# The subtractions that split dt and dt*u into bf16 parts, on GpSimd instead of VectorE

## The diff under test

The four subtractions of a split go from VectorE's program to GpSimd's, which makes the first two after the output product of a segment's step 0 and the other two after that of step 1; the split of segment 0 stands ahead of its loop. SyncE issues the twelve transfers of dt*u's rows ahead of the twelve of dt's.

```diff
-                for a in range(2):
+                for a in (1, 0):
                     for part, rows in enumerate((at(1 + a, seg), rest[a][0], rest[a][1])):
                         for j in range(NJ):
                             sp.dma_start(stack[seg % 2][a][DB * part:DB * part + DB, j],
...
+            def split_first(seg):
+                if seg % B == 0:
+                    pool.wait_ge(s("dt_ready"), seg // B + 1)
+                if seg:
+                    pool.wait_ge(s(f"stack_in{(seg - 1) % 2}"), STACKED * ((seg - 1) // 2 + 1))
+                else:
+                    pool.wait_ge(s("xc_ps"), NPAIR * NG)
+                    pool.wait_ge(s("z_ps"), NPAIR * NG)
+                for a in range(2):
+                    nc.gpsimd.tensor_tensor(rest[a][0], at(1 + a, seg), high(at(1 + a, seg)), ALU.subtract).then_inc(s("rest_mid"), 1)
+            def split_second(seg):
+                pool.wait_ge(s("rest_mid"), 2 * (seg + 1))
+                for a in range(2):
+                    ins = nc.gpsimd.tensor_tensor(rest[a][1], rest[a][0], high(rest[a][0]), ALU.subtract)
+                ins.then_inc(s("rest_ready"), 1)
+            split_first(0)
+            split_second(0)
             pool.wait_ge(s("dt_ready"), NG)
             pool.wait_ge(s("b_ev"), NPAIR * NG)
             for t in range(NSEG * NSTEP):
                 if t % 4 == 0:
                     input_term(t + 3)
                 output_term(t)
+                if t % NSTEP == 0 and t // NSTEP < NSEG - 1:
+                    split_first(t // NSTEP + 1)
+                if t % NSTEP == 1 and t // NSTEP < NSEG - 1:
+                    split_second(t // NSTEP + 1)
...
-            def split(seg):
...
-                    if u == 1:
-                        split(0)
...
-                if t % NSTEP == 2 and t // NSTEP < NSEG - 1:
-                    split(t // NSTEP + 1)
```

## The computation

```python
u = jax.nn.silu(xconv)
dbc = jnp.einsum('bld,ed->ble', u, W_xproj)
...
dt = jax.nn.softplus(jnp.einsum('blr,dr->bld', dt_lo, W_dt) + b_dt)
A = -jnp.exp(A_log)
def step(h, t):
    dt_t, B_t, C_t, u_t = t
    h = h * jnp.exp(dt_t[:, :, None] * A) + (dt_t * u_t)[:, :, None] * B_t[:, None, :]
    y = jnp.einsum('bds,bs->bd', h, C_t)
    return (h, y)
```

## Baseline

| | |
|---|---|
| median of 3 runs | 1202.66 us (1198.1 to 1206.92) |
| profiled execution, its own time | 1200.51 us |
| profiled execution, span | 1198.7 us |
| TensorE busy | 883.5 us (74%) |
| VectorE busy | 839.6 us (70%) |
| ScalarE busy | 528.2 us (44%) |
| GpSimd busy | 522.8 us (44%) |
| chain that ended last, by engine | VectorE 37%, TensorE 36%, issue 12% |
| chain that ended last, largest lines | L1524 15%, L1508 6%; L1489 2% |

### One profiled run, no edit

The page is one execution under the profiler, slowest core; times in us unless marked ns, Lnnn a source line. Parts: engine busy times, 40 slices in busy tenths (PEclk is TensorE's granted clock), DMA queues, the critical chain, the costliest instruction groups (busy, mean ns, idle before and its releaser), DMA issues.

```text
span 1198.7 us, 10951 instructions
## 1 busy us (share of the span) xinstructions
PE 883.5 (74%) x3525; PEld 398.4 (33%) x3525; DVE 839.6 (70%) x1082; ACT 528.2 (44%) x1022; POOL 522.8 (44%) x309
## 2 busy tenths in 40 slices
PE   4586065486956999795487788678778778878787
PEld 3243033464934566453111111111111111113366
DVE  0133989876543222305999999999999999996466
ACT  0247140146352444556555455455445444444631
POOL 0000655840010000000298888788778778884100
PEclk8798578667656999998666555755655665567987
DMA  9900000330100000001011101101100110100001
GB/s 215 168 0 1 0 0 0 78 77 0 54 1 0 1 1 0 1 1 36 13 29 39 27 12 38 38 11 29 39 20 18 38 31 8 39 1 0 1 10 30
DMA packets 28246, 33.05 MB, mean 28 GB/s; under 512 B 10142, under 2 KB 27550, under 8 KB 27678
## 3 DMA queue, kind: packets, MB, share of 16 engines
q1 hardware_dynamic: 28190, 32.36, 12.1%
HBM read 17.57 MB, written 1.20 MB: 16 GB/s over the span
## 4 chain that ended last, share of the span: by engine, by line
DVE 37%; PE 36%; issue 12%; ACT 8%; SPq 2%; POOL 2%; DMA 2%; DVEq 0%; ACTq 0%; POOLq 0%
DVE pair_arrays L1524 15%; DVE pair_arrays L1508 6%; PE PS L576 3%; PE PS L585 3%; PE PS L735 2%; DVE pair_arrays L1489 2%; PE PS L601 2%; ACT pair_arrays L882 2%; PE PS L717 2%; PE PS L512 2%; PE PS L827 2%; PE PS L707 2%; DMA big<-in_x 2%; DVE pair_arrays L1342 2%; SPq L360 2%
## 5 line engine op out<-in xcount | busy, mean ns | idle before, releaser
L1225 POOL TENSOR_TENSOR pair_arrays<-pair_arrays 128x736 f32<-128x736 f32 x192 | 336.4, 1756 | 91.5 <-DVE pair_arrays L1524 90.7
L882 ACT ACTIVATE PS<-PS,A_negative 128x368 f32<-128x368 f32 x384 | 191.3, 538 | 149.8 <-PE PS L717 149.3
L1524 DVE TENSOR_TENSOR_SCAN pair_arrays<-PS,scan_carry,pair_arrays 128x368 f32<-128x368 f32 x256 | 236.4, 965 | 0.2
L1233 POOL TENSOR_TENSOR pair_arrays<-pair_arrays,token_weights 128x736 f32<-128x736 f32 x48 | 83.8, 1745 | 197.4 <-DVE big L1476 197.4
L1508 DVE TENSOR_TENSOR pair_arrays<-pair_arrays,PS 128x736 f32<-128x736 f32 x144 | 129.1, 896 | 8.7 <-PE PS L707 8.7
L735 PE MATMUL PS<-pair_arrays,weights 128*32 128x368 f32 x768 | 131.5, 765 | 1.4 <-POOL pair_arrays L1225 1.4
L1187 POOL TENSOR_TENSOR big<-pair_arrays 128x1104 f32<-128x1104 f32 (+15 forms) x32 | 60.7, 1916 | 154.1 <-DVE pair_arrays L1296 118.4
L1524 DVE TENSOR_TENSOR_SCAN pair_arrays<-PS,pair_arrays 128x368 f32<-128x368 f32 x128 | 110.7, 906 | 1.9 <-ACT PS L882 1.8
L707 PE MATMUL PS<-spread_rows,token_weights 96*128 96x368 bf16 x192 | 70.8, 466 | 37.8 <-DVE pair_arrays L1508 24.4
L717 PE MATMUL PS<-spread_rows,token_weights 96*128 96x368 bf16 x192 | 72.0, 473 | 28.7 <-DVE pair_arrays L1524 27.0
L717 PE MATMUL PS<-pair_arrays,token_weights 96*128 96x368 bf16 x192 | 72.9, 478 | 26.9 <-DVE pair_arrays L1524 25.2
(11 more groups left out here) (192 smaller groups left out, 1402.7 us busy)
## 6 DMA issues: line engine op xcount, KB each, us to landing
big<-in_x SPq DMA_DIRECT2D x8, 1024.0 KB, 20.2
big<-decay_rows SPq DMA_DIRECT2D x4, 1104.0 KB, 15.4
spread_rows<-pair_arrays SPq DMA_DIRECT2D x96, 46.0 KB, 1.9
pair_arrays<-pair_arrays SPq DMA_DIRECT2D x96, 46.0 KB, 1.9
spread_rows<-big SPq DMA_DIRECT2D x48, 46.0 KB, 1.9
pair_arrays<-big SPq DMA_DIRECT2D x48, 46.0 KB, 1.9
weights<-in_wts SPq DMA_DIRECT2D x1, 2204.0 KB, 24.7
big<-in_wexp SPq DMA_DIRECT2D x1, 1536.0 KB, 7.4
```

Of the source, the lines that this page charges most:

```text
L882: return nc.scalar.activation(o, i, fn, **kw)
L1225: nc.gpsimd.tensor_tensor(hcbuf[t % NRING], hbuf[t % NRING], c4(seg).unsqueeze(1).to_broadcast([128, 2, G]), ALU.mult).then_inc(s("hc_read ...
L1233: nc.gpsimd.tensor_tensor(bx[t % NRING], b4(t // NSTEP).unsqueeze(1).to_broadcast([128, 2, G]), moved, ALU.mult).then_inc(s("bx_ready"), 1)
L1524: nc.vector.tensor_tensor_scan(hbuf[t % NRING][:, h, :], PS[:, 4 + 2 * (t % 2) + h, 0:G], bx[t % NRING][:, h, :], carry[:, a:a + 1] if k e ...
```

## Expected

VectorE was taken to bound the scan loop; with its 3.7 us of subtractions moved to GpSimd and 0.8 us of waits allowed, a segment falls from 42.5 to about 39.6 us, 32 us in eleven: 1171 us, range 1157 to 1190.

## Measured

The edit saved 3.5% of the run time.

| | before | after |
|---|---|---|
| median | 1200.38 us (1196.56 to 1206.92, 4 runs) | 1158.99 us (1158.26 to 1159.34, 4 runs) |
| profiled execution, span | 1198.7 us | 1156.5 us |
| VectorE busy | 839.6 us | 799.4 us |
| GpSimd busy | 522.8 us | 553.7 us |
| GpSimd idle ahead of its output products | 91.5 us | 24.0 us |

After is 0.9649 of before, with a 95% interval of 0.9603 to 0.9695: 41.4 us less by the medians, 38.8 of which are the scan loop's in the two traces.

The account below looks back on a forecast made before the run.

Parts of the forecast that it names:

- VectorE sets the pace: Scan loop: VectorE's groups have almost no idle time ahead of them, 0.2 us before 256 scans.
- 3.7 us a segment, 41 us in eleven: Scan loop: VectorE time for four subtractions, 2 x 1.35 + 1.00 us a segment, all taken off VectorE.
- 0.88 us for a subtraction on GpSimd: Scan loop: estimate from half the elements of GpSimd's products; 3.5 us for four, 38.6 us of GpSimd a segment.
- 0.8 us a segment for waits between two full engines: First steps of a segment: GpSimd falls behind, TensorE and VectorE wait now and then; 0.8 us allowed.
- 39.6 us for a segment: Scan loop: forecast segment length after the change, 2.9 us less than before.
- the 42.5 of the forecast: Scan loop before: segment length in us, from ten segments between splits at 591.06 and 1015.7 us.
- Nothing for segment 0: Segment 0's split: no gain counted for moving it, since VectorE stood idle 6.85 us soon after.
- The new order of the transfers gains nothing: SyncE's transfers: no gain from the new order, since the reader waits for all 24 of a segment.
- The way to a slower kernel: GpSimd's strided 2-byte subtractions take 2.4 us each, segment 45.5 us, time 1235 us; slower by over 1%: chance 0.05.
- 32 us forecast: Scan loop: total gain claimed, 2.9 us a segment in eleven segments.

## Afterwards

### Why the prediction was right

The time was forecast at 1171 us, with 1157 to 1190 as the range, and came to 1158.99 us. The main cause is the one forecast: in the scan loop VectorE was busy nearly without a gap (495.8 of 509.7 us), the four subtractions of each segment held it up, and GpSimd does them in time in which it used to wait for VectorE. The loop became 38.8 us shorter, from 509.7 to 470.9 us.

- "VectorE sets the pace" held, before and after: its scans with a carry waited 0.2 us in all before and 0.4 us after.
- "3.7 us a segment, 41 us in eleven", the time that the subtractions take from VectorE, was close: their rows add up to 39.6 us in the loop. What the prediction didn't see is what this time was. It was of two kinds. The first is a wait. With the split left on VectorE, but as products of the same shape with one input read from PSUM instead of SBUF, and one scan earlier in the program, the loop took 491.6 us: 18.1 us of the 38.8 were VectorE waiting for GpSimd inside its own instructions. The other 20.7 us were work: the four instructions of a segment without that wait take 21.6 us in eleven segments, and some 0.8 us of that were lost again, as said below. With two SBUF inputs again, in the very place where the PSUM form stood, the loop took 501.7 us; there the first two subtractions of the segments were 8.0 us shorter in all than before, with less of a GpSimd product left to wait for, and the loop was 8.0 us shorter too.
- "0.88 us for a subtraction on GpSimd" was a little high: 0.80 us, all 24 first subtractions between 788 and 807 ns. With 35.1 us of products that makes 38.3 us of GpSimd's time a segment, not 38.6.
- "0.8 us a segment for waits between two full engines", 8.8 us in eleven, is the term that was mis-sized; it came to 0.8 us in all. Without the 39.6 us of subtractions the loop before would take 470.1 us, and the loop after took 470.9. From the first pair in the loop at 584.73 us to the last at 973.79 lie ten segments of 38.9 us, where the forecast had 39.6 us for a segment. (Before, a segment took 42.4 us from first pair to first pair; the 42.5 of the forecast ran to the second instruction of the last pair.) With GpSimd's subtractions cut from 368 to 8 columns, 26 us less work for it, the loop took the same 470.9 us. GpSimd falls behind after the split and catches up within the segment, and the buffers of four steps were enough for that.
- "Nothing for segment 0" missed 1.0 us: from that group's product dt*u to the loop's first product with B it took 549.5 to 585.1 us before and 544.8 to 579.4 after, 34.6 instead of 35.6.
- "The new order of the transfers gains nothing" held: with the old order back the kernel took 1157.3 us.
- The way to a slower kernel, 2.4 us for a subtraction whose input is strided and of 2 bytes, didn't come: 0.80 us. No run shows the 2.4.

So of the 12 us by which the forecast was high, 6.8 are the loop (32 us forecast, 38.8 measured), 1.0 is segment 0, and 2.3 are the starting point, 1202.66 us then and 1200.38 with one more run; the other 2 can't be assigned. The difference of the medians, 41.4 us, is known only to between 36.6 and 47.7 us by its interval, and the time lies 2 us above the lower end of the range: that it fell inside was partly luck. Between the two profiled executions 42.2 us lie: 38.8 in the loop, 1.0 in segment 0, 4.7 ahead of the first split, in code that the change doesn't touch, and 2.3 the other way behind the loop, where the same code took 103.9 us before and 106.2 after.

### What to carry to other kernels

When an engine that is hardly ever idle sets the pace and its neighbour waits for it, work of the pacing engine is worth its full time there, and can be nearly free on the neighbour, as long as the buffers between the two hold the neighbour's lag. Look at the spread of one shape's durations before pricing it: here 517 to 2079 ns for the same instruction was a wait that the profile books as busy time. Here an instruction of VectorE that ran beside GpSimd was kept out of that wait by taking one of its inputs from PSUM; where the operand can't lie there, moving the instruction to GpSimd takes both the wait and the work off VectorE.

### What the runs showed of the hardware

A VectorE subtraction with two inputs from SBUF was held up while GpSimd worked on a product: the first pair took 2.5 to 2.8 us in all eleven segments of the loop before, against 0.99 us with GpSimd idle, and ended 0.40 us after GpSimd's product in the two places looked at here (718.15 against 717.75 us, and 593.57 against 593.17). It goes the other way too: GpSimd's product that began at 591.22 us, 0.16 us after such a subtraction, took 1.95 us instead of 1.74. Its row in the timeline of before:

```profile
591.22 1.95 POOL L1225 TENSOR_TENSOR pair_arrays<-pair_arrays 128x736 f32<-128x736 f32 x1 [0.72 <-DVE pair_arrays L1524]
```

VectorE instructions with one input from PSUM were untouched: all 44 products from PSUM took 530 to 539 ns, those beside a running GpSimd product among them, and the scans 964 ns after, with GpSimd busier, against 965 ns before. The idle time ahead of the first subtractions is 0.0 us, so nothing in that column shows the wait; it stands in the duration.

The Trainium skill has this, on the page "SBUF — State Buffer", section "Who interferes with whom": "A DVE instruction with two SBUF inputs contends with a GpSimd instruction that reads SBUF" (DVE is VectorE), and the contention is an exclusive lock on a pair of ports that the two engines share. The traces here agree, with the 2.09 us of a pair with two SBUF inputs against 0.98 us with one, and the 10.1 us between the loops of the two kernels that differ in that input. The ports themselves no run shows.
